# A two-layer graph GRU in fp32 on one core: row 0 split into two halves, 16 early two-layer tiles in place of 12, transposes written as products with the identity

## The chip, the core and the metric

One core of a Trainium2 chip (trn2) runs the whole program. The metric is the device time of one execution in microseconds. The kernel before takes 936.88 us (median of 3 runs, 936.68 to 937.49).

## What is computed

```python
h = jnp.maximum(_layernorm(x), 0.0)                    # x: (8192, 64)
def _ggc(x, adj, W, wih, whh, bih, bhh):
    m = adj @ (x @ W)                                  # adj: (8192, 8192), fp32
    gi, gh = m @ wih.T + bih, x @ whh.T + bhh
    r = sigmoid(i_r + h_r); z = sigmoid(i_z + h_z)     # thirds of gi and gh
    n = tanh(i_n + r * h_n)
    return (1.0 - z) * n + z * x
h1 = relu(_ggc(h, adj, W1, ...)); h2 = relu(_ggc(h1, adj, W2, ...))
out = x + h2
```

The cost is in the two products with `adj`, which has 268 MB. The products with `W` and `wih` are merged into one small matrix, so a layer multiplies `adj` by 64 columns of state.

## The kernel before

`adj` is cut into 16 x 16 tiles (i, j) of 512 x 512 (1 MB, four chunks of 128 source tokens by 512 target tokens). For each tile the state of column block j is the stationary operand and the tile is the moving one. `y` holds for each token the two states side by side: `Y1`, the input of layer 1 (h0), and `Y2`, the input of layer 2 (h1). h1 of block t exists only when row t of layer 1 is complete, so the rows are walked one after the other (loop `t`, list `TURN[t]`). There are five kinds of tiles:

- `one`: above the diagonal by 3 or more (91 tiles). Layer 1 only, `ahead_product`: four products with 64 stationary columns, chunks by turns into the lower and the upper 64 partitions of the accumulator, so two run side by side (`halves`, L387).
- held: (t, t) to (t, t+2), 45 tiles kept in `hold` until their h1 is there. Same products. Their second layer runs as `due_products` before entry 6 (`DUE_AT`) of a later turn.
- `two`: the 91 `one` tiles, loaded a second time for layer 2 (`late_products`, L387), spread over the later turns or left for the end (`LAST`).
- `both`: below the diagonal (108 tiles). Both layers from one load by Strassen's scheme in Winograd's form: 14 half-wide products on 256 columns (L415). Four sums of quarters by VectorE (`block_sum`, L671 to L679) and stationary differences by GpSimd (`column_terms`) come first.
- `fore`: 12 tiles below the diagonal, (15..11, 0), (15..12, 1), (15..13, 2), that are taken early, in turns 1 to 3, as soon as column j has its h1. Both layers by four plain products with 128 stationary columns (`fore_product`, L438). VectorE adds the result to `acc2` (`add_late`, L660).

Tiles that aren't held pass through a ring of 7 slots; SyncE issues all loads in the order of use, and the load of a tile waits until TensorE is done with the tile 7 back (`load_passing`, L280). So DMA runs at most 7 tiles ahead. 347 tiles are loaded in all.

At the end of row t comes a chain: VectorE joins the messages (`join_messages`, with one more addition, L692, for rows that have `fore` tiles; `join_second`, two operations, five for those rows), ScalarE moves 64 partitions of `up`, `messages` adds, TensorE makes the gates before entry 2 of the next turn (`GATES_AT`, L461 to L466), then sigmoid, tanh, blend, and before entry 5 (`TURN_AT`) TensorE transposes the new state (`turn_h1`, two `pe.transpose`, L482), from where ScalarE writes `Y2` (L611).

At the start x comes in six pieces (`PIECES`). VectorE and ScalarE make the layer norm piece by piece (L745 to L754: sum, mean, centre, then ScalarE's square, sum, ScalarE's root, reciprocal, product). GpSimd copies the result to a flat tile (L358), and after each tile of row 0 TensorE transposes one block of it (`turn_h0`, two `pe.transpose`, L476), which ScalarE stores in `hs` (L546). In row 0 tile (0, j) waits for the piece that holds block j.

Of the kernel before, what the change touches and what calls it, by code (L numbers as in the profile page):

```python
# [5 lines left out]
def adjacency_gru_two_layers(nc: bass.Bass, adj: bass.AP, x: bass.AP, x_feat: bass.AP, consts: bass.AP, out: bass.AP):  # L6
# [25 lines left out]
    PIECES = [(3, 4), (4, 6), (6, 9), (9, 13), (13, 16), (0, 3)]  # L32
    ORDER = [b for piece in PIECES for b in range(*piece)]
# [29 lines left out]
    GATES_AT, TURN_AT, DUE_AT = 2, 5, 6  # L63
# [9 lines left out]
    def count_tile(layer, i, j, through_ring):  # L73
        number[layer, i, j] = len(number) + 1
        if through_ring:
            passing[layer, i, j] = len(passing)
# [3 lines left out]
    FORE_AT = [[] for t in range(NB + 1)]  # L80
# [3 lines left out]
    EARLY = [tile for places in FORE_AT for place, tile in places]  # L84
    FORE_ROWS = sorted({tile[0] for tile in EARLY})

    TURN = []
    for t in range(NB + 1):  # L90
        single = [("one", t, j) for j in ahead(t)] + [("two", i, j) for i, j in AGAIN[t]]
        double = [("both", t, j) for j in range(t if t < NB else 0) if (t, j) not in EARLY]
# [9 lines left out]
        for place, tile in FORE_AT[t]:  # L102
            TURN[t].insert(place, ("fore",) + tile)

    for t in range(NB + 1):
        for n, (kind, i, j) in enumerate(TURN[t]):
            if n == DUE_AT and t < NB:
# [3 lines left out]
            if kind in ("two", "fore"):  # L111
                group[i, j] = len(group)
            count_tile(2 if kind == "two" else 1, i, j, True)
        if t < NB:
            for j in held(t):
                count_tile(1, t, j, False)
# [7 lines left out]
    doubles = [(i, j) for t in range(NB) for kind, i, j in TURN[t] if kind == "both"]  # L124
# [6 lines left out]
    for t in range(NB + 1):  # L131
        places = [n for n, (kind, i, j) in enumerate(TURN[t]) if kind == "both"]
        steps = [(p, k) for p in places for k in range(4)]
        SUMS_AT.append([[] for _ in TURN[t]])
        for n, (kind, i, j) in enumerate(TURN[t]):
            room = ROOM[kind] + (len(due(t)) if n == DUE_AT else 0)
            while steps:
# [4 lines left out]
                SUMS_AT[t][n].append((TURN[t][p][1:], k))  # L142
# [3 lines left out]
    def fores_before(t):  # L146

        return max([group[tile] + 1 for tile in EARLY if tile[0] == t], default=0)
# [6 lines left out]
    with ctx:  # L155
# [26 lines left out]
        eps = sb("eps", [P, 1])  # L182

# [16 lines left out]
        def gate_set(q):  # L200
            return q % 2 if q >= NB else 0

        def cat_of(q):
            return cat[q % 2 if q < NB else (q - NB) % CATS]

        def cat_freed(q):

            return q - 1 if q < NB + 2 else NB if q == NB + 2 else q - CATS + 1


        def quarters(tile):
            return tile[:, 0:2, 0:HB], tile[:, 2:4, 0:HB], tile[:, 0:2, HB:BLK], tile[:, 2:4, HB:BLK]

# [20 lines left out]
        h0_flat = sem("h0_flat")  # L234
# [40 lines left out]
        def _(sp):  # L275
            def load_passing(layer, i, j):
                n = passing[layer, i, j]
                if n >= RING:
                    sp.wait_ge(tile_done, freed_by[n - RING])
                sp.dma_start(ring[:, n % RING], adj[i, j]).then_inc(ring_in[n % RING], 16)  # L280
# [6 lines left out]
            for t in range(NB):  # L287
                for n, (kind, i, j) in enumerate(TURN[t]):
                    load_passing(2 if kind == "two" else 1, i, j)
                    if t == 0 and n + 1 < len(PIECES):  # L290
                        load_x(n + 1)
                    if t == 0 and n == 0:
                        sp.dma_start(cst[:, :], consts).then_inc(consts_in, 16)
                for j in held(t):
# [4 lines left out]
                    sp.dma_start(hold[:, s], adj[t, j]).then_inc(hold_in[s], 16)  # L299
            for kind, i, j in TURN[NB]:  # L300
                load_passing(2, i, j)
# [13 lines left out]
        def _(pool):  # L315
# [8 lines left out]
            def cat_state(q, row):  # L324
# [3 lines left out]
                pool.tensor_copy(cat_of(q)[LO, 0:HB], hs[LO, row, :]).then_inc(cat_lo, 1)  # L328

            def column_sum(j):  # L330
# [3 lines left out]
                pool.wait_ge(h1_kept, j + 1)  # L334
                pool.wait_ge(tile_done, max(n for (layer, i, col), n in number.items() if layer == 1 and col == j
                                            and (i <= j or (i, j) in EARLY)))
# [13 lines left out]
            def keep_state(t):  # L350
                pool.wait_ge(mix_ready, t + 1)
                pool.tensor_scalar(hs[:, t, :], mix[0], 0.0, None, ALU.max).then_inc(hs_kept, 1)  # L352
# [3 lines left out]
            for k, (b0, b1) in enumerate(PIECES):  # L356
                pool.wait_ge(h0_ready, k + 1)
                pool.tensor_copy(x_tok[:, b0 * C:b1 * C, :], y[:, b0:b1, :, Y1].rearrange("p b c d -> p (b c) d"))\  # L358
                    .then_inc(h0_flat, 1)
# [513 lines left out]
```

## Time and profile before

| | before |
|---|---|
| median of 3 runs | 936.88 us |
| the profiled execution | 936.61 us |
| its span (first to last instruction) | 934.8 us |
| TensorE busy | 911.9 us (98%) |
| VectorE busy | 610.4 us (65%) |
| GpSimd, ScalarE busy | 239.8 us (26%), 110.8 us (12%) |
| read from HBM | 368.58 MB, 397 GB/s over the span |
| granted TensorE clock, mean | 0.998 |

Busy time is the time in which an engine has an instruction running. Matmuls are pipelined and their ends are modelled, so a product's own length and the time that it adds to a stream differ; what a tile costs is read from the chain of waits, where the next tile begins. The slices of the page are 1/40 of the span, 23.4 us each.

### The profile page before, as it was taken

The page shows a single profiled execution, that of the slowest core. Times are in us where ns is not written, and L with a number is a line of the kernel's source. Part 1 is how long each engine was busy: PE and PEld are TensorE (multiplying, and loading weights), DVE is VectorE, ACT ScalarE, POOL GpSimd, SP SyncE. Part 2 cuts the span into 40 slices and gives each one's busy share as a digit, 9 for nine tenths or more (in the row PEclk, how much of TensorE's full clock was granted, in tenths as well). Part 3 has the DMA queues.
Part 4 walks back from the last instruction along what each step waited for, and adds up shares of the span by engine and source line. Part 5 has one row for each costly group of instructions (what it writes and reads, how often), then busy time and mean ns, then how long its engine had stood idle before and what let it go on. Part 6 is the DMA issues. An engine that isn't in the chain of part 4 may idle for free.

```text
span 934.8 us, 14387 instructions
## 1 busy us (share of the span) xinstructions
PE 911.9 (98%) x5876; PEld 418.5 (45%) x5876; DVE 610.4 (65%) x938; ACT 110.8 (12%) x239; POOL 239.8 (26%) x313
## 2 busy tenths in 40 slices
PE   6899999999999999999999999999999999999996
PEld 1223334344443535454453645546455464553332
DVE  5411414265374848585776958879687798886887
ACT  3220100000101010100001010010100101002553
POOL 1200202033141413141432414324143252441100
PEclk9999999999999999999999999999999999999999
DMA  9999999999999999999999999999999999999993
GB/s 361 421 422 421 421 421 421 421 420 422 420 421 421 416 420 399 422 383 423 388 410 418 364 422 388 407 409 363 422 386 408 407 385 389 354 404 422 382 371 124
DMA packets 53634, 371.62 MB, mean 398 GB/s; under 512 B 5952, under 2 KB 8128, under 8 KB 8896
## 3 DMA queue, kind: packets, MB, share of 16 engines
q1 hardware_dynamic: 53568, 370.70, 97.6%
q8 instruction: 46, 0.75, 0.3%
q14 instruction: 20, 0.16, 0.1%
HBM read 368.58 MB, written 2.10 MB: 397 GB/s over the span
## 4 chain that ended last, share of the span: by engine, by line
PE 91%; DMA 7%; DVE 1%; ACT 1%; issue 0%; DVEq 0%; ACTq 0%
PE low L415 35%; PE late L387 25%; PE up L387 21%; DMA ring<-adj_tiles 6%; PE late L438 5%; PE hr_ps L464 1%; PE hr_ps L461 1%; PE iz_ps L461 1%; PE up L461 1%; PE hr_ps L482 1%; PE up L464 0%; DMA hs<-x_tok 0%; PE hr_ps L476 0%; PE iz_ps L488 0%; ACT L588 0%
## 5 line engine op out<-in xcount | busy, mean ns | idle before, releaser
L387 PE MATMUL up<-ring,y 128*64 128x512 f32 x728 | 171.4, 607 | 12.6 <-DVE y L754 8.1
L387 PE MATMUL late<-ring,y 128*64 128x512 f32 x728 | 168.1, 596 | 0.8 <-DVE acc L660 0.8
L660 DVE TENSOR_TENSOR acc<-late,acc 128x512 f32<-128x512 f32 x135 | 92.7, 687 | 104.7 <-PE late L387 54.1
L415 PE MATMUL low<-ring,terms 128*64 128x256 f32 x864 | 157.5, 379 | 0.0
L346 POOL TENSOR_TENSOR terms<-y 128x256 f32<-128x256 f32 x108 | 92.5, 856 | 190.6 <-PE low L415 189.5
L671 DVE TENSOR_TENSOR sums<-ring 128x512 f32<-128x512 f32 x108 | 113.6, 1052 | 36.3 <-PE low L415 22.2
L415 PE MATMUL low<-ring,y 128*64 128x256 f32 x864 | 111.6, 379 | 0.0
L415 PE MATMUL low<-sums,y 128*64 128x256 f32 x864 | 111.6, 379 | 0.0
L415 PEld LDWEIGHTS low<-ring,terms 128*64 128x64 f32 x864 | 90.2, 137 | 46.7
L415 PE MATMUL low<-sums,terms 128*64 128x256 f32 x432 | 110.9, 379 | 0.0
L387 PEld LDWEIGHTS up<-ring,y 128*64 128x64 f32 x728 | 49.8, 138 | 107.6 <-issue 88.9
L679 DVE TENSOR_TENSOR sums<-ring,sums 128x512 f32<-128x512 f32 x108 | 87.8, 813 | 3.7
L673 DVE TENSOR_TENSOR ring<-ring 128x512 f32<-128x512 f32 x108 | 88.6, 821 | 0.0
L387 PEld LDWEIGHTS late<-ring,y 128*64 128x64 f32 x728 | 49.9, 137 | 86.3 <-issue 81.1
L348 POOL TENSOR_TENSOR terms<-y 128x128 f32<-128x128 f32 x108 | 87.7, 812 | 0.0
L352 POOL TENSOR_SCALAR hs<-mix_first 128x256 f32<-128x256 f32 x16 | 13.5, 845 | 285.8 <-DVE mix_first L770 285.8
L415 PEld LDWEIGHTS low<-ring,y 128*64 128x64 f32 x864 | 62.1, 137 | 51.6 <-issue 27.4
L387 PE MATMUL up<-hold,y 128*64 128x512 f32 x360 | 80.5, 593 | 1.5 <-DMA hold<-adj_tiles 1.5
L387 PE MATMUL late<-hold,y 128*64 128x512 f32 x360 | 80.4, 593 | 0.0
L676 DVE TENSOR_TENSOR sums<-ring,sums 128x512 f32<-128x512 f32 x108 | 77.1, 714 | 0.0
L415 PEld LDWEIGHTS low<-sums,y 128*64 128x64 f32 x864 | 62.1, 137 | 31.1
L576 ACT ACTIVATE joint<-low 128x256 f32<-128x256 f32 x15 | 5.7, 383 | 540.8 <-PE low L415 540.8
(114 smaller groups left out, 647.5 us busy)
## 6 DMA issues: line engine op xcount, KB each, us to landing
ring<-adj_tiles SPq DMA_DIRECT2D x302, 1024.0 KB, 12.0
hold<-adj_tiles SPq DMA_DIRECT2D x45, 1024.0 KB, 12.8
hold<-x_feat SPq DMA_DIRECT2D x2, 1024.0 KB, 11.9
out_feat<-hold SPq DMA_DIRECT2D x16, 128.0 KB, 5.4
hs<-x_tok SPq DMA_DIRECT2D x3, 384.0 KB, 14.1
cst<-consts SPq DMA_DIRECT2D x1, 518.0 KB, 6.8
hs<-x_tok SPq DMA_DIRECT2D x1, 512.0 KB, 11.7
hs<-x_tok SPq DMA_DIRECT2D x1, 256.0 KB, 5.7
```

Of the source, the lines that this page charges most:

```text
L346: pool.tensor_tensor(terms[:, m % 2, 1:3], t2.unsqueeze(1).to_broadcast([P, 2, 2, D]), y[:, j, :, Y2].rearrange("p (g u) d -> p g u d", g= ...
L348: pool.tensor_tensor(terms[:, m % 2, 0], b22, t2, ALU.subtract).then_inc(terms_ready, 1)
L352: pool.tensor_scalar(hs[:, t, :], mix[0], 0.0, None, ALU.max).then_inc(hs_kept, 1)
L387: last = pe.matmul(acc[half, :], st[:, c, cols], tile[:, c, :], start=first and c < 2, stop=True, skip_group_check=True)
L415: return pe.matmul(low[bank][half, part], st, moving, start=first, stop=True, skip_group_check=True)
L438: last = pe.matmul(late[g % 2][:, :], y[:, j, c, :], tile[:, c, :], start=c == 0, stop=True, skip_group_check=True)
L461: pe.matmul(bank[half, S_PART], cst[:, w[layer]], src[:, h * HB:(h + 1) * HB], start=True, stop=True, skip_group_check=True)
L660: dve.tensor_tensor(acc2[:, row, :], late[g % 2][:, :], acc2[:, row, :], ALU.add).then_inc(late_added, 1)
L671: dve.tensor_tensor(s3, a11, a21, ALU.subtract).then_inc(s3_ready, 1)
L673: dve.tensor_tensor(a21, a21, a22, ALU.add).then_inc(s1_ready, 1)
L676: dve.tensor_tensor(s2, a22, s3, ALU.subtract).then_inc(s2_ready, 1)
L679: dve.tensor_tensor(s4, a12, s2, ALU.subtract).then_inc(s4_ready, 1)
```

## The change

Row 0 of layer 1 is computed as two steps, `u = 0` and `u = 1`, for 256 target tokens each (`part_of`); from `u = 2` on a step is a whole row, row `u - 1` (`row_of`). The tiles of row 0 are loaded as two half tiles of 512 KB, each in a ring slot of its own, or as two shares of a held tile. The half tiles (0, 3), (0, 4) and (0, 5) of both halves come together at the start (`WITH_FIRST`); the rest of the second half comes in step 1. Each half has its own gates, its own transposition of h1 and 256 tokens of the state.

As h1 of the first 256 tokens of block 0 exists after step 0, the `fore` tiles of column 0 are cut into source halves of 512 KB: (15..8, 0), part 0 in step 1, part 1 in step 2. With (15..11, 1) and (15..13, 2) this makes 16 `fore` tiles; 104 `both` tiles remain. `fore_product` now has 64 stationary columns to a product, layer 2 into the lower and layer 1 into the upper 64 partitions.

`turn_h0` and `turn_h1` are ordinary products with the identity as the moving operand. `turn_h0` reads `y` itself, so GpSimd's copy (L358) goes; it takes two blocks at a time, 8 times, at listed places (`H0_AT`), into the banks of `low`. The layer norm drops one VectorE operation for each piece, sums the next piece while ScalarE squares, and loads ScalarE's table ahead of the first square. The pieces are cut anew, and x pieces 0 and 1 are issued ahead of the first tile. The host permutes rows and columns of block 0 to fit; the second layer of row 0 reads its tiles through a view (`joined`).

```diff
-    PIECES = [(3, 4), (4, 6), (6, 9), (9, 13), (13, 16), (0, 3)]
+    PIECES = [(3, 4), (4, 6), (6, 10), (10, 14), (14, 16), (0, 3)]
+    H0_AT = [{5: [4], 9: [6, 8], 13: [10], 15: [12], 16: [0]}, {1: [14], 6: [2]}]
...
+    U = NB + 1
+    def row_of(u):
+        return max(u - 1, 0)
+    def part_of(u):
+        return u if u < 2 else None
...
-    GATES_AT, TURN_AT, DUE_AT = 2, 5, 6
+    DUE_AT = 6
+    GATES_AT = [2, 3] + [2] * (U - 1)
+    BLEND_AT = [3, 5] + [3] * (U - 1)
+    TURN_AT = [5, 8] + [5] * (U - 1)
...
-    FORE_AT[1] = [(6, (15, 0)), (7, (14, 0)), (10, (13, 0)), (11, (12, 0)), (14, (11, 0))]
-    FORE_AT[2] = [(6, (15, 1)), (7, (14, 1)), (10, (13, 1)), (11, (12, 1))]
-    FORE_AT[3] = [(6, (15, 2)), (7, (14, 2)), (10, (13, 2))]
+    FORE_AT[1] = [(9, (15, 0, 0)), (10, (14, 0, 0)), (11, (13, 0, 0)), (12, (12, 0, 0)), (13, (11, 0, 0)), (14, (10, 0, 0)), (15, (9, 0, 0)), (16, (8, 0, 0))]
+    FORE_AT[2] = [(7, (15, 0, 1)), (8, (14, 0, 1)), (9, (13, 0, 1)), (10, (12, 0, 1)), (11, (11, 0, 1)), (12, (10, 0, 1)), (13, (9, 0, 1)), (14, (8, 0, 1))]
+    FORE_AT[3] = [(6, (15, 1, None)), (8, (14, 1, None)), (9, (13, 1, None)), (10, (12, 1, None)), (12, (11, 1, None))]
+    FORE_AT[4] = [(6, (15, 2, None)), (8, (14, 2, None)), (9, (13, 2, None))]
...
+    WITH_FIRST = [3, 4, 5]
...
+                if part is None:
+                    sp.dma_start(ring[:, n % RING], adj[i, j]).then_inc(ring_in[n % RING], 16)
+                else:
+                    sp.dma_start(ring[:, n % RING, 0:2], adj[i, j][:, 2 * part:2 * part + 2, :])\
+                        .then_inc(ring_in[n % RING], 16)
...
-                for c in range(C):
-                    last = pe.matmul(late[g % 2][:, :], y[:, j, c, :], tile[:, c, :], start=c == 0, stop=True,
-                                     skip_group_check=True)
+                for k, c in enumerate(range(C) if part is None else (2 * part, 2 * part + 1)):
+                    for half, state in ((LO, Y2), (HI, Y1)):
+                        last = pe.matmul(late[g % 2][half, :], y[:, j, c, state], tile[:, k, :], start=k == 0, stop=True,
+                                         skip_group_check=True)
...
+                    chunk = (lambda c: joined(tile, c)) if row == 0 else (lambda c: tile[:, c, :])
...
+            def turned(dst, st):
+                return pe.matmul(dst, st, cst[:, IDENT], start=True, stop=True, skip_group_check=True)
...
-                for k in range(2):
-                    last = pe.transpose(t_ps[:, k * P:(k + 1) * P], hs[:, b, k * P:(k + 1) * P], cst[:, IDENT])
+                for k in range(4):
+                    for h, half in enumerate((LO, HI)):
+                        last = turned(low[i % 2][half, k * P:(k + 1) * P], y[:, b + k // 2, k % 2 * 2 + h, Y1])
...
-            def turn_h1(t):
-                pe.wait_ge(mix_ready, t + 1)
-                for k in range(2):
-                    last = pe.transpose(t_ps[:, k * P:(k + 1) * P], mix[0][:, k * P:(k + 1) * P], cst[:, IDENT])
+            def turn_h1(u):
+                pe.wait_ge(mix_ready, u + 1)
+                for k in range(width(u) // P):
+                    for g, half in enumerate((LO, HI)):
+                        last = turned(t_ps[half, k * P:(k + 1) * P], mix[0][:, k * P + g * D:k * P + (g + 1) * D])
...
-                pool.tensor_copy(x_tok[:, b0 * C:b1 * C, :], y[:, b0:b1, :, Y1].rearrange("p b c d -> p (b c) d"))\
-                    .then_inc(h0_flat, 1)
...
+            act.activation(table_loaded[:, :], eps[:, :], ACT.Sqrt)
```

## Rows read from the trace of the kernel before

**Rows 1.** The page's slices: TensorE's busy tenths, and GB/s moved.
```profile
PE   6899999999999999999999999999999999999996
GB/s 361 421 422 421 421 421 421 421 420 422 420 421 421 416 420 399 422 383 423 388 410 418 364 422 388 407 409 363 422 386 408 407 385 389 354 404 422 382 371 124
```

**Rows 2.** Busy time by stretch: length, PE, PEld, DVE, ACT, POOL, PEclk, DMA share, GB/s.
```profile
0.00:8.00 8.00, 0.00 (x0) 0.00 (x0) 1.96 (x7) 3.28 (x4) 0.74 (x6) 1.00 0.73 242
8.00:20.00 12.00, 11.29 (x33) 3.39 (x34) 8.99 (x16) 3.22 (x7) 1.83 (x3) 1.00 1.02 424
20.00:120.00 100.00, 94.07 (x412) 32.82 (x414) 28.43 (x47) 16.65 (x36) 10.94 (x16) 1.00 1.01 421
120.00:840.00 720.00, 720.00 (x4890) 350.86 (x4888) 497.50 (x723) 46.33 (x106) 216.27 (x269) 1.00 1.00 405
```

**Rows 3.** Waits of TensorE up to 121 us: total us, times, longest.
```profile
PE up L387 <- DMA ring<-adj_tiles: 4.4, 14, 0.9
```

**Rows 4.** TensorE in order of time: start, us, operation, idle before; tiles (1, 5) and (2, 10).
```profile
56.33 1.94 PE L387 MATMUL up<-ring,y 128*64 128x512 f32 x8 [0.54 <-DMA ring<-adj_tiles]
...
118.64 1.94 PE L387 MATMUL up<-ring,y 128*64 128x512 f32 x8 [0.17 <-DMA ring<-adj_tiles]
```

**Rows 5.** The chain of waits in row 1: start, us, what.
```profile
69.94 7.06 PE late L438 x16
77.00 3.58 PE up L387 x16
...
91.23 3.63 PE late L438 x8
94.86 3.61 PE up L387 x16
```

**Rows 6.** The chain from the end of row 4 into row 5.
```profile
239.66 3.02 PE low L415 x28
242.68 8.58 PE up L387 x40
251.27 0.43 PE hr_ps L461 x4
...
252.72 5.30 PE up L387 x24
258.02 0.37 PE hr_ps L482 x2
258.39 1.87 PE up L387 x8
```

**Rows 7.** The slower of DMA's first stretches, columns as in rows 2 for TensorE alone.
```profile
6.00:8.00 2.00, 0.00 (x0) 1.00 0.95 302
```

**Rows 8.** The first 20 us in order of time.
```profile
2.92 0.42 DVE L745 TENSOR_REDUCE ln_stat<-hs 128x4 f32<-128x256 f32 x1 [2.92 <-DMA hs<-x_tok]
...
4.08 1.28 ACT L586 ACT_TABLE_LOAD   x1 [4.08 <-DVE hs L747]
...
8.13 3.68 PE L387 MATMUL up<-ring,y 128*64 128x512 f32 x8 [8.13 <-DVE y L754]
...
18.00 1.94 PE L387 MATMUL up<-ring,y 128*64 128x512 f32 x8
```

**Rows 9.** Groups by line and shape: busy us, mean ns of one.
```profile
L660 DVE TENSOR_TENSOR acc<-late,acc 128x512 f32<-128x512 f32 x135 | 92.7, 687 | 104.7 <-PE late L387 54.1 <-PE late L438 48.6 <-DVE left_m L820 0.2
...
L387 PEld LDWEIGHTS late<-ring,y 128*64 128x64 f32 x728 | 49.9, 137 | 86.3 <-issue 81.1 <-DVE acc L660 1.3
```

**Rows 10.** VectorE in order of time at the end of row 11, which has an early tile.
```profile
606.62 0.69 DVE L692 TENSOR_TENSOR left_m<-left_m,acc 64x512 f32<-64x512 f32 x1
...
609.99 0.69 DVE L716 TENSOR_TENSOR cat_pair<-cat_pair,m_up 64x512 f32<-64x512 f32 x1
```

**Rows 11.** The chain of waits at the same place.
```profile
610.88 1.72 PE late L387 x8
612.59 0.43 PE hr_ps L461 x4
```

More of the change, by code:

```diff
@@ L85, in adjacency_gru_two_layers, with key, count_tile @@
-    FORE_ROWS = sorted({tile[0] for tile in EARLY})
-    TURN = []
-    for t in range(NB + 1):
-        single = [("one", t, j) for j in ahead(t)] + [("two", i, j) for i, j in AGAIN[t]]
-        double = [("both", t, j) for j in range(t if t < NB else 0) if (t, j) not in EARLY]
+    def key(layer, i, j, part):
+        return (layer, i, j) if part is None else (layer, i, j, part)
+    def count_tile(layer, i, j, through_ring, part=None):
+        tile = key(layer, i, j, part)
+        number[tile] = len(number) + 1
+        if through_ring:
+            passing[tile] = len(passing)
@@ new lines, in adjacency_gru_two_layers @@
+    FORE_AT[4] = [(6, (15, 2, None)), (8, (14, 2, None)), (9, (13, 2, None))]
+    FORES = [tile for places in FORE_AT for place, tile in places]
+    EARLY = {tile[:2] for tile in FORES}
+    FORE_ROWS = sorted({tile[0] for tile in FORES})
+    WITH_FIRST = [3, 4, 5]
+    TURN = []
+    for u in range(U + 1):
+        t = row_of(u)
+        single = [("one", t, j, part_of(u)) for j in ahead(t) if u != 1 or j not in WITH_FIRST]
+        if u == 0:
+            for j in WITH_FIRST:
+                single.insert(single.index(("one", 0, j, 0)) + 1, ("one", 0, j, 1))
+        double = []
+        if u >= 2:
+            single += [("two", i, j, None) for i, j in AGAIN[t]]
+            double = [("both", t, j, None) for j in range(t if t < NB else 0) if (t, j) not in EARLY]
@@ L101, in adjacency_gru_two_layers @@
         TURN.append(order)
[L102 to L107, printed above, removed]
+        for place, tile in FORE_AT[u]:
+            TURN[u].insert(place, ("fore",) + tile)
+    for u in range(U + 1):
+        t = row_of(u)
+        for n, (kind, i, j, part) in enumerate(TURN[u]):
+            if n == DUE_AT and 2 <= u < U:
                 for r in due(t):
@@ L286, in _ @@
             load_x(0)
[L287 to L292, printed above, removed]
+            load_x(1)
+            for u in range(U):
+                t = row_of(u)
+                for n, (kind, i, j, part) in enumerate(TURN[u]):
+                    load_passing(2 if kind == "two" else 1, i, j, part)
+                    if u == 0 and n == 0:
                         sp.dma_start(cst[:, :], consts).then_inc(consts_in, 16)
+                    if u == 0 and n + 2 < len(PIECES):
+                        load_x(n + 2)
                 for j in held(t):
@@ L568, in tanh @@
                 act.wait_ge(n_pre_ready, q + 1)
[L569 removed]
+                col, gate = BIH.start + 3 * layer + 2, n_gate[gate_set(q)][:, 0:width(q)]
                 act.activation(gate, gate, ACT.Tanh, bias=cst[:, col:col + 1]).then_inc(n_ready, 1)
@@ L729, in candidate @@
                 dve.wait_ge(z_ready, q + 1)
-                dve.tensor_tensor(dst, iz[k][:, N_PART], dst, ALU.add).then_inc(n_pre_ready, 1)
+                dve.tensor_tensor(dst, iz[k][:, 0:n], dst, ALU.add).then_inc(n_pre_ready, 1)
             def blend(q, row):
-                k = gate_set(q)
+                k, n = gate_set(q), width(q)
+                cols = state_cols(q) if q < U else slice(0, HB)
                 dve.wait_ge(n_ready, q + 1)
                 dve.wait_ge(z_ready, q + 1)
-                step(dve.tensor_tensor(mix[k], hs[:, row, :], n_gate[k], ALU.subtract))
```

468 lines of the change are left out of this document (270 added, 198 removed).

## The prediction

> **What bounds the kernel now.** I read the page's slices first. TensorE is at nine tenths or more from the second or third slice to the last but one, and DMA moves 421 GB/s up to a third of the span and less, unevenly, after that [rows 1]. Two engines near their limit call for a cut by stages. From 20 to 120 us DMA runs at 421 GB/s without a break while TensorE is busy 94 of 100 us; from 120 to 840 us TensorE is busy 720 of 720 us and DMA falls to 405 GB/s [rows 2]. So the first stage waits for bytes, and the second for products. The waits say where the one becomes the other: 14 waits for a ring tile up to 121 us [rows 3], the last before tile (2, 10), which TensorE starts at 118.64 [rows 4]. Behind it every product adds its own length to the end.
>
> That gives the rule for the sum. End = (arrival of the last tile that TensorE waits for) + (TensorE's work from there on). Tile (1, 5), the 18th load, starts at 56.33 and tile (2, 10), the 43rd, at 118.64 [rows 4]: 25 loads in 62.31 us, 2.49 us each. A tile that is taken before the hand-over costs 2.49 us of arrival and takes its products out of the work behind. Worth doing only for tiles whose products last longer than that.
>
> **What tiles cost TensorE.** One layer: 8.58 us for 5, so 1.716. `both`: 3.02. Gates 1.45 and the transposition 0.37, and the first tile behind each is 0.15 longer: 5.30 for three tiles against 5.15, and 1.87 against 1.716 [rows 6]. So a gate is 1.60 and a transposition 0.52. Two `fore` tiles take 7.06, with 0.15 behind them (3.58 for two tiles against 3.43): 7.21. One alone takes 3.63 and 0.18: 3.81 [rows 5].
>
> **The change, by parts.**
>
> *Load order up to (2, 10).* Row 0 is 16 tiles in either version. Row 1 was 12 `one`, 5 `fore`, 1 `both`, 3 held. Now steps 1 and 2 take 16 half `fore` tiles, 8 full ones, so 3 more. Tile (2, 10) is the 46th load: arrival + 3 x 2.49 = **+7.47 us**, at 126.1, if DMA doesn't pause.
>
> *Work behind (2, 10).* `both` 107 before, 103 after (104 less (1, 0)): -4 x 3.02 = -12.08. `fore` before: three pairs and a single, 3 x 7.21 + 3.81 = 25.44. After: 5 in column 1, 3 in column 2. Each is 8 products of 64 columns side by side, the form of `one` twice over: 2 x 1.716 = 3.43, and nothing behind it, as the shape is that of the tiles around it. 8 x 3.43 = 27.46, so **+2.02**. At worst the form stays as dear as now, 3.60 each: +3.4. Together **-10.06**, at worst -8.7.
>
> *Transpositions.* 15 lie behind (2, 10). Four products with 128 moving columns two by two are an eighth of a tile's streaming, 4 x 128 against 4 x 512 columns, so 0.43, and without the 0.09 around them a saving of 0.09. But each is two instructions with a weight load of 0.137 [rows 9], and four such loads in a row on each half of the array are 0.55: then nothing is saved. I take 0.05: 15 x 0.05 = **-0.75**, bounds -1.4 and +0.5.
>
> A rule bears on the last two parts. The Trainium skill, TensorEngine Tiling (Array Packing), Key Properties, says that changing the tiling mode, unlike changing the tile, drains TensorE. The 0.15 us behind gates, transpositions and 128-column tiles agrees with it. By the rule alone the whole 0.09 would go each time, and the sum would be 0.6 us lower.
>
> *Row 0's second layer through `joined`.* 16 tiles with the moving operand in runs of 128. The trace has no such view; the nearest is the 256-column quarters of `both`, 3.02 / 14 = 0.216 for a product, against 1.716 / 8 = 0.2145 for the same columns in full runs: 1%. Zero to 16 x 0.02 = +0.3; I take 0.
>
> *The start.* Sooner, not later: ScalarE's table load of 1.28 at 4.08 moves under the load of x, and one VectorE step goes, so the first product starts at about 6.3 instead of 8.13 [rows 8]. That gains nothing by itself: DMA's bytes set the pace up to (2, 10), and they are the same. The same holds for GpSimd's copies and for the 16 small transpositions that become 8 larger ones. They count only as slack. How much is there? The 7th half tile has 3.67 MB of tiles and 2.63 MB of x and constants before its end. At 242 GB/s up to 8 us and 424 from there [rows 2] that is 18.3 us, and about 1.4 more until TensorE sees it: 19.7. From there step 0 has 13 half tiles of 0.86 and five double transpositions of about 1.0 (half a tile's products in weight loads): 16.2, so it ends at about 35.9. The 20th half tile, (0, 6) of the second half, is the 10th full load: 118.64 - 33 x 2.49 = 36.5. In time. From there to 126.1, 89.6 us, TensorE has: 13 half tiles 11.2, 8 `fore` 27.5, 15 tiles of row 1 25.7, (1, 0) 3.0 and some 1.5 of waiting for its block sums, the due tile 1.7, five tiles of row 2 8.6, gates 3.6, transpositions 3.1: 85.9. Some 3.5 us of slack, of which perhaps 3 are usable.
>
> *Chain of the first half.* Its gates stand before entry 3, the transposition before entry 8: five half tiles, 5 x 1.25 = 6.2 us, for sigmoid, tanh and the blend on half the columns. On full columns the chain now fits into the three tiles between gates and transposition, 5.30 us, with no gap before the latter [rows 6]. `messages`, VectorE's adds and the chain queue behind each other in the same order as before. If the transposition is late, TensorE stands, first at the cost of the slack. The new waits of `turn_h0` for ScalarE's store of the block pair two back hold up half tiles on TensorE in the same way; on ScalarE the stores stand between the squares of the layer norm, 8 where there were 16. GpSimd's `column_sum` moves behind the terms of the first `both` tiles in turns with early tiles; those `both` tiles stand at the end of the turn. Eight half `fore` tiles add 8 VectorE additions of 0.69 [rows 9] at one per 1.72 us, beside the products.
>
> *Rows 8 to 10* become rows with early tiles: 0.69 more in the join, and `join_second` with five operations. Row 11 is such a row now: its addition (L692) is at 606.62, `messages` ends at 610.7, and the gates start at 612.59 right behind the tile that starts at 610.88, with no gap [rows 10, 11]. Nothing.
>
> *SyncE* issues 24 more loads, queued 7 ahead; the issue isn't on the path.
>
> **Sum.** +7.47 - 10.06 - 0.75 = -3.3 us. The profiled execution took 936.61 with a span of 934.8, so 1.8 lie around the span: span 931.5, execution 933.3. The median is 0.27 above the profiled execution: **933.6 us**, -0.36%. Its own range: with the dear `fore` form and no cheaper transposition 936.2, with all savings 932.6 and a little less if a wait goes that I don't see: 932 to 936.
>
> **Rivals.**
>
> *A: TensorE falls behind before (2, 10).* More than 3 us late, it no longer waits for tiles, and each further us is one at the end. For it: the first tile took 3.68 us against 1.94 for the same at 18.00 [rows 8], though the granted clock is 1.00 (2.4 GHz) from 8 to 20 us [rows 2]; the first half tiles will be slow too, and two chains now stand where one was. Against it: the first product comes 1.8 us sooner, and the slack has to be used up first. 6 us late: 3 are lost, 936.6, no change.
>
> *B, the other side: half tiles load slower.* 48 half loads carry 24 tiles, 59.8 us at full rate. The lowest rate of DMA at work in the trace is 302 GB/s, from 6 to 8 us, when x, constants and the first tiles mix [rows 7]. At that rate 59.8 x (421 / 302 - 1) = 23.6 us come on top: 957. It decides from 2.4% of loss (no gain by measure) and makes the kernel slower from 8.6%. A pause of DMA works alike: seven slots of half tiles hold 8.7 us of work instead of 17.4. Against it: from 8 to 20 us x pieces of three and four blocks, 384 and 512 KB, passed through the same queue, and the rate was 424 [rows 2].
>
> The Trainium skill, DMA: Bandwidth & Descriptors, Measured, has the rule to batch transfers to 1 MiB or more for 75% of peak. It speaks against the change; the 424 GB/s over 8 to 20 us disagrees for a queue that is never empty. By the rule the time would go the way of rival B.
>
> *C: the change does what it says, but rows 8 to 10 wait for the longer join.* One addition of 0.69 and three more operations of no more than that [rows 10], 2.8 us each row, 8.3 in all: 941.9. Against it stands row 11.
>
> **How the numbers follow.** Forecast 0.64, A 0.17, B 0.10, C 0.05; 0.04 for a gain beyond 932, from waits that I don't see. What a measurement of this kernel can tell from no change is about 0.2%, 1.9 us: faster is below 935.0, slower above 938.8. The forecast lies below 935.0 but for its dear end (0.06 of 0.64), A does up to a lateness of 4.4 us (0.04 of 0.17). Faster 0.58 + 0.04 + 0.04 = 0.66; slower is most of B and C and the end of A: 0.16; the same 0.18. The range takes in A, half of C and the near end of B: 931.0 to 939.2.
>
> **What would show it.** In the trace after: the last wait for a ring tile before (2, 10) at about 126 us, 126 - 840 without a wait of TensorE; DMA at 421 GB/s from 20 to 120 us; no 0.15 us behind `fore` tiles, 3.43 for one; first products near 6.3 us, first `fore` near 47 instead of 70. Wrong would be: a last wait much earlier than 126 us (A), under 415 GB/s up to 120 us (B), idle TensorE ahead of the gates of rows 8 to 10 (C), or `joined` tiles longer than 1.75 us.

## The result, and the profile after

Timed in eight runs each, the kernel after takes 940.22 us (938.48 to 941.33) and the kernel before 936.93 (936.54 to 937.81). The ratio is 1.0031, interval 1.002 to 1.0042: slower by 0.31%, where -0.36% was forecast. The profiled execution took 940.48 with a span of 938.7, against 936.61 and 934.8.

The slices of the page after, in GB/s, answer to [rows 1]:

```profile
GB/s 344 409 396 379 423 421 421 420 422 420 420 421 420 420 410 415 407 421 397 422 384 420 375 424 386 408 420 361 422 372 407 417 381 393 347 403 420 391 372 126
```

The first four slices were 361, 421, 422 and 421; now they are 344, 409, 396 and 379. The stretches of the kernel after, cut where the rate changes, answer to [rows 2] (columns: length, TensorE busy and its instructions, granted clock, DMA share, GB/s):

```profile
0.00:8.00 8.00, 0.61 (x4) 1.00 0.69 212
8.00:20.00 12.00, 10.13 (x48) 1.00 1.03 413
20.00:52.00 32.00, 31.05 (x340) 1.00 1.03 409
52.00:60.00 8.00, 8.00 (x40) 1.00 0.99 357
60.00:84.00 24.00, 21.99 (x130) 1.00 1.02 418
84.00:96.00 12.00, 12.00 (x58) 1.00 0.95 342
96.00:120.00 24.00, 21.02 (x108) 1.00 1.01 423
120.00:240.00 120.00, 118.56 (x664) 1.00 1.01 421
240.00:840.00 600.00, 599.50 (x4307) 1.00 1.00 403
```

Three kinds of loss stand here. The start is lower (212 against 242 up to 8 us). From 20 to 52 us, while half tiles are loaded, DMA is full (share 1.03) and yet moves 409 GB/s instead of 421. And two slumps, 357 and 342 GB/s, stand at 52 to 60 and 84 to 96 us, where the half tiles of column 0 come. In the second the DMA engines are at 0.95 instead of 1.03, so part of it is idle time.

What this does to TensorE is seen in its waits in the kernel after (engine, line, releaser: total, times, longest), against [rows 3]:

```profile
PE up L460 <- DMA ring<-adj_tiles: 15.1, 15, 7.4
PE late L460 <- DVE acc L782: 1.3, 2, 0.8
```

and in its timeline (start, length, instructions; in brackets the idle time ahead and its releaser), against [rows 4]:

```profile
7.39 1.97 PE L460 MATMUL up<-ring,y 128*64 128x256 f32 x8 [7.39 <-DMA ring<-adj_tiles]
...
130.25 1.94 PE L460 MATMUL up<-ring,y 128*64 128x512 f32 x8 [0.48 <-DMA ring<-adj_tiles]
...
132.73 1.94 PE L460 MATMUL up<-ring,y 128*64 128x512 f32 x8
```

The first product waits for its tile and not for the layer norm. The last line is tile (2, 10), at 132.73: the hand-over from bytes to products is 14.09 us later than before, not 7.47. TensorE doesn't wait for (2, 10) itself here; its last wait is for the tile ahead of it, (2, 9), at 130.25, which is also 14.09 us later than in the kernel before:

```profile
116.16 1.94 PE L387 MATMUL up<-ring,y 128*64 128x512 f32 x8 [0.48 <-DMA ring<-adj_tiles]
```

The chain of waits of the kernel after, against [rows 4 to 6], has the price of each part and the last gates, where the sum ends; it is cut to the pieces used below:

```profile
50.21 13.97 PE late L527 x64
...
143.25 10.30 PE late L527 x48
...
155.27 3.43 PE late L527 x16
158.70 5.15 PE up L460 x24
...
273.99 0.44 PE hr_ps L562 x8
274.43 1.72 PE up L460 x8
...
929.85 1.08 PE up L551 x8
```

Three whole `fore` tiles take 10.30, one 3.43, and the three tiles behind it take their bare length, 5.15. A transposition takes 0.44, and the tile behind it 1.72. The last gates stand at 929.85. In the chain of the kernel before they are here:

```profile
925.97 1.08 PE up L461 x8
```

**Where the 3.9 us of span went.** Arrival: 132.73 - 118.64 = +14.09. Work from there to the last gates: 797.12 (929.85 - 132.73) against 807.33 (925.97 - 118.64) = -10.21. Sum +3.88, and the spans differ by 3.9. The forecast had +7.47 and -10.81. So of the miss of 7.2 us (a span of 938.7, forecast 931.5) all but 0.6 stands before tile (2, 10).

**How the late 6.6 us lie.** A stretch at a lower rate loses (421 - rate) / 421 of its length. 20 to 52 us: 0.9. 52 to 60: 1.2. 60 to 84: 0.2. 84 to 96: 2.25. From 0 to 20 the two versions differ by 0.9 (212 and 413 against 242 and 424). Together 5.45. Some 1.1 us are not in this list. A control run of the kernel before (x8, below) has (2, 10) 0.6 us later than the profiled one, so a difference of that size can be scatter. The bytes point at something else too. By the stretches above, 51.2 MB had been moved when (2, 9) started, and all loads up to it, with x and the constants, have 49.8; in the kernel before it was 47.5 against 46.7. So about 0.55 MB more of later tiles, 1.3 us at 421 GB/s by this estimate, had come ahead of a tile that TensorE waited for. Why is open.

### The profile page after: what moved, and what is told of

Read it like the earlier page. It is cut to its first block, busy times and chain, and to the rows that moved or that the text cites. A ratio compares the mean times of both kernels' runs of the same rounds, so it can differ in the third digit from the quotient of the medians.

```text
span 938.7 us, 15242 instructions
## 1 busy us (share of the span) xinstructions
PE 913.2 (97%) x6260; PEld 432.9 (46%) x6260; DVE 606.6 (65%) x946; ACT 109.9 (12%) x237; POOL 229.4 (24%) x304
## 4 chain that ended last, share of the span: by engine, by line
PE 87%; DMA 10%; DVE 1%; issue 0%; SPq 0%; ACT 0%; DVEq 0%
PE low L502 33%; PE late L460 24%; PE up L460 20%; DMA ring<-adj_tiles 10%; PE late L527 6%; PE hr_ps L554 1%; PE hr_ps L551 1%; PE iz_ps L551 1%; PE up L551 1%; PE hr_ps L562 1%; PE up L554 0%; PE low L562 0%; DVE acc L782 0%; PE iz_ps L585 0%; SPq L348 0%
## 5 line engine op out<-in xcount | busy, mean ns | idle before, releaser
L460 PE MATMUL up<-ring,y 128*64 128x512 f32 (+1 forms) x832 | 173.4, 554 | 15.4 <-DMA ring<-adj_tiles 15.1
L782 DVE TENSOR_TENSOR acc<-late,acc 128x512 f32<-128x512 f32 x147 | 101.1, 688 | 108.5 <-PE late L460 55.4
L502 PE MATMUL low<-ring,terms 128*64 128x256 f32 x832 | 151.7, 379 | 0.0
L793 DVE TENSOR_TENSOR sums<-ring 128x512 f32<-128x512 f32 x104 | 107.5, 1034 | 50.0 <-DMA ring<-adj_tiles 25.2
L417 POOL TENSOR_TENSOR terms<-y 128x256 f32<-128x256 f32 x104 | 88.0, 846 | 187.5 <-PE low L502 186.5
L460 PEld LDWEIGHTS up<-ring,y 128*64 128x64 f32 x832 | 59.2, 141 | 109.3 <-issue 82.1
L502 PE MATMUL low<-sums,terms 128*64 128x256 f32 x416 | 106.8, 379 | 0.0
L423 POOL TENSOR_SCALAR hs<-mix_first 128x256 f32<-128x256 f32 (+1 forms) x17 | 13.7, 807 | 328.2 <-DVE mix_first L907 328.2
L801 DVE TENSOR_TENSOR sums<-ring,sums 128x512 f32<-128x512 f32 x104 | 82.9, 797 | 3.6
L502 PEld LDWEIGHTS low<-ring,y 128*64 128x64 f32 x832 | 59.8, 137 | 51.4 <-issue 28.3
L460 PE MATMUL up<-hold,y 128*64 128x512 f32 (+1 forms) x384 | 80.6, 566 | 0.4 <-DMA hold<-adj_tiles 0.4
L798 DVE TENSOR_TENSOR sums<-ring,sums 128x512 f32<-128x512 f32 x104 | 73.7, 709 | 0.0
## 6 DMA issues: line engine op xcount, KB each, us to landing
ring<-adj_tiles SPq DMA_DIRECT2D x281, 1024.0 KB, 11.6
```

The source lines that it names most:

```text
L417: pool.tensor_tensor(terms[:, m % 2, 1:3], t2.unsqueeze(1).to_broadcast([P, 2, 2, D]), y[:, j, :, Y2].rearrange("p (g u) d -> p g u d", g= ...
L423: pool.tensor_scalar(hs[:, row_of(u), state_cols(u)], mix[0][:, 0:width(u)], 0.0, None, ALU.max)\
L460: last = pe.matmul(acc[half], st[:, c, cols], chunk(c), start=first and c < 2, stop=True, skip_group_check=True)
L502: return pe.matmul(low[bank][half, part], st, moving, start=first, stop=True, skip_group_check=True)
L782: dve.tensor_tensor(acc2[:, row, :], late[g % 2][:, :], acc2[:, row, :], ALU.add).then_inc(late_added, 1)
L793: dve.tensor_tensor(s3, a11, a21, ALU.subtract).then_inc(s3_ready, 1)
```

## Experiments

Every ratio is to the kernel before, timed beside it on the same chip; places in the trace, such as the start of tile (2, 10), are from one profiled execution each. The theories: the loads of half tiles are slow because a ring slot that holds half a tile makes the ring shorter (slots); because of where the halves lie in HBM (addresses); because of their form, 512 KB and runs of 4 KB for each partition where a whole tile has 8 KB (form). And two questions about the rest: what the new forms of the products are worth without the halves, and whether the start costs anything.

### x1: two half tiles in one ring slot

On the kernel after, so that 7 slots hold 14 half tiles; a semaphore for each half slot:

```diff
-                n = passing[tile]
-                if n >= RING:
-                    sp.wait_ge(tile_done, freed_by[n - RING])
+                slot, half = spot[tile]
+                if needs[tile]:
+                    sp.wait_ge(tile_done, needs[tile])
...
-                    sp.dma_start(ring[:, n % RING, 0:2], adj[i, j][:, 2 * part:2 * part + 2, :])\
-                        .then_inc(ring_in[n % RING], 16)
+                    sp.dma_start(ring[:, slot, 2 * half:2 * half + 2], adj[i, j][:, 2 * part:2 * part + 2, :])\
+                        .then_inc(ring_in[slot][half], 16)
...
```

> The kernel after, but two half tiles share one ring slot, so that the seven slots hold 14 half tiles and 7 MB stay in flight. Theory S (DMA ran dry because the ring counts tiles, not bytes): DMA moves 400 GB/s or more from 84 to 96 us, where it moved 364, 289 and 373, and from 56 to 60, where it moved 320; tile (2, 10) starts 2.5 to 3.5 us sooner than at 132.73; the time falls by about 3 us, to 937. Theory A (TensorE is behind before the hand-over): DMA pauses elsewhere, (2, 10) starts within 0.5 us of 132.7, the time stays at 940. Theory R (half loads are slow by themselves) leaves 407 to 412 GB/s from 20 to 52 us in either case.

Measured: 939.98 us (938.92 to 940.77), ratio 1.0025 (1.0015 to 1.0034), against 1.0031 for the change: not told apart. Tile (2, 10) starts at 132.08, only 0.65 sooner, about the size of the scatter. So neither the 2.5 to 3.5 us nor the 3 us of theory S came. The stretches of this kernel at the two slumps:

```profile
52.00:60.00 8.00, 8.00 (x40) 1.00 1.00 354
84.00:96.00 12.00, 12.00 (x58) 1.00 1.02 392
```

The second slump shrinks from 342 to 392, and DMA is busy again there (1.02); the first stays, though the ring holds twice as many half tiles. The slots are one cause of the second slump alone.

### x2 and x3: the form of the loads, in the kernel before

x2 loads each ring tile as two DMAs of 512 KB, nothing else; held tiles stay whole. x3 keeps one DMA of 1 MB, but every tile is stored as two halves, so that a partition's 8 KB come as two runs of 4 KB (held tiles too):

```diff
-                sp.dma_start(ring[:, n % RING], adj[i, j]).then_inc(ring_in[n % RING], 16)
+                for h in (slice(0, 2), slice(2, 4)):
+                    sp.dma_start(ring[:, n % RING, h], adj[i, j][:, h, :]).then_inc(ring_in[n % RING], 16)
...
```

```diff
-                sp.dma_start(ring[:, n % RING], adj[i, j]).then_inc(ring_in[n % RING], 16)
+                sp.dma_start(ring[:, n % RING].rearrange("p (u c) n -> p u (c n)", u=2),
+                             adj[i, j].rearrange("u p c n -> p u (c n)")).then_inc(ring_in[n % RING], 16)
...
```

> The kernel before, but each of the 302 ring tiles is loaded by two DMAs of 512 KB into the same slot; held tiles stay whole. Theory R (a load of 512 KB with 4 KB to a partition runs at 409 to 410 GB/s where a whole one runs at 421): 20 to 120 us falls from 421 to about 411 GB/s, tile (2, 10) starts some 2.5 us later than at 118.64, and the time rises by about 2.5 us, to 939.5. If the 409 came from the mix with x or from the ring alone: 421 GB/s as before, and the time within 0.5 us of before.

> The kernel before, one DMA of 1 MB to a tile as before, but the tile lies in HBM as two halves, so that each partition gets two runs of 4 KB in place of one of 8 KB; held tiles too. If the length of the run sets the rate: 409 to 411 GB/s from 20 to 120 us and a time of some 940 us (43 loads of 2.49 us, 2.8% longer, is 3 us). If the number of DMAs does: 421 GB/s and the time of before within 0.5 us.

Measured: x2 948.99 us, ratio 1.012 (1.0105 to 1.0136); x3 949.09 us, ratio 1.0123 (1.0106 to 1.014). Stretches of x2, then of x3:

```profile
20.00:52.00 32.00, 26.65 (x118) 1.00 1.02 412
```

```profile
20.00:52.00 32.00, 26.22 (x116) 1.00 1.03 409
...
240.00:840.00 600.00, 594.04 (x4196) 1.00 1.01 396
```

One DMA or two makes no difference; runs of 4 KB instead of 8 KB take DMA from 421 to 409 GB/s, with its engines full. The packet records agree: from 20 to 52 us a packet takes 163 ns for 4 KB in the mean (x3) and 314 for 8 KB (the kernel before), so two short ones are 4% longer. This is the 409 of the kernel after from 20 to 52 us. The Trainium skill, DMA: Bandwidth & Descriptors, Measured, has the rule to batch to 1 MiB or more for 75% of peak, for DMAs that GpSimd issues. Here, with loads from SyncE, 512 KB loads in a full queue come within about 3% of 421 GB/s, and a 1 MB load with the same runs is no better, so the size of the transfer isn't what counts here; the run for each partition is.

The time rose by far more than the arrival, and by far more than the 2.5 to 3 us expected. In x3 tile (2, 10) starts at

```profile
121.37 1.94 PE L389 MATMUL up<-ring,y 128*64 128x512 f32 x8 [0.26 <-DMA ring<-adj_tiles]
```

2.73 us later, near what 43 loads make that are 2.9% longer (43 x 2.49 x 0.029 = 3.1). But the kernel is 11.6 us slower, and the span of the profiled execution 13.0. Of the rest, 6.3 us are waits of TensorE for VectorE's adds behind the hand-over (waits of x3; the kernel before has 0.8 us of these):

```profile
PE late L389 <- DVE acc L662: 7.1, 11, 1.2
```

Another 1.4 us are waits for tiles behind (2, 10); some 2.6 were not followed up. TensorE's busy time from 240 to 840 us is 594.04 of 600 in x3, 600.00 before. So "Behind it every product adds its own length to the end", the rule of the prediction's sum, does not hold once DMA is at 409 GB/s.

### x5, x6 and x8: the addresses

The rows of `adj` are stored 17 MB apart instead of 16, with a tile row of 17 tiles of which one is never read. x5 does it to the kernel after, x6 to x1, x8 to the kernel before as the control:

```diff
-    adj_tiles = np.empty((NB, NB, P, C, BLK), adj.dtype)
+    adj_tiles = np.zeros((NB, NB + 1, P, C, BLK), adj.dtype)
...
-        adj_tiles[i] = adj[i].transpose(1, 4, 3, 2, 0).reshape(NB, P, C, BLK)
+        adj_tiles[i, :NB] = adj[i].transpose(1, 4, 3, 2, 0).reshape(NB, P, C, BLK)
...
```

> The kernel after with one more, unused tile at the end of each row of tiles in HBM, so that the early tiles (15, 0) to (8, 0) lie 17 MB apart and not 16. Theory H (eight loads in a row at a stride of 16 MB slow each other in HBM; DMA is busy there, 0.99 and 0.95, but moves 357 and 342 GB/s): 395 GB/s or more from 52 to 60 us, 375 or more from 84 to 96, tile (2, 10) some 2 us sooner than 132.7, the time at 938.5. Theory S (the ring runs dry): the rates of 52 to 60 and 84 to 96 us as before within 15 GB/s, and the time within 0.7 us of 940.2.

> Both: padded rows of tiles in HBM, and two half tiles to a ring slot. If the two causes add up (H and S): 405 GB/s or more in both stretches, tile (2, 10) near 129.5, which leaves the 409 GB/s of half loads and a slower start; the time 937 to 937.5, the same as before. If H is false: as with half slots alone, 354 and 392 GB/s and 940.0.

> The kernel before with padded rows of tiles in HBM, a control: its early tiles come two by two with others between them and 421 GB/s stands from 20 to 120 us, so by theory H nothing changes there, and the time is within 0.7 us of before. A rival, that the padding itself moves the rate: other rates from 20 to 120 us.

Measured: x5 938.13 us, ratio 1.0007 (0.9997 to 1.0016), wholly below that of the change. x6 937.42, ratio 1.0002 (0.9993 to 1.001). x8 937.21, ratio 0.9999 (0.999 to 1.0008): in the kernel before, which loads whole tiles, the addresses change nothing. Its tile (2, 10), 0.57 us later than in [rows 4], gives the scatter:

```profile
119.21 1.94 PE L387 MATMUL up<-ring,y 128*64 128x512 f32 x8 [0.17 <-DMA ring<-adj_tiles]
```

The two slumps in x5:

```profile
52.00:60.00 8.00, 8.00 (x40) 1.00 1.03 410
84.00:96.00 12.00, 12.00 (x60) 1.00 1.00 377
```

in x6:

```profile
52.00:60.00 8.00, 8.00 (x40) 1.00 1.03 409
84.00:96.00 12.00, 12.00 (x58) 1.00 1.02 416
```

and tile (2, 10) in the timelines of x5, then of x6:

```profile
130.44 1.94 PE L460 MATMUL up<-ring,y 128*64 128x512 f32 x8
```

```profile
129.21 1.94 PE L471 MATMUL up<-ring,y 128*64 128x512 f32 x8
```

The first slump is one of addresses: padding alone lifts it from 357 to 410. The second is one of addresses and slots: 342, with either one 377 or 392, with both 416. In x5 the DMA engines are at 1.00 there, near the 1.03 of a full queue, and yet move only 377; so what the slots add is not idle time alone, and how it comes about is open. Padding brings (2, 10) 2.3 us forward, the half slots 1.2 more (0.65 without padding), each with a scatter of some 0.6. That x6 is faster than x5 is not shown (the intervals overlap).

The Trainium skill, DMA: Bandwidth & Descriptors, Latency and other measured facts, tells of HBM copies whose partitions' rows lie 4 or 8 MiB apart, that run at about half rate, and of a padded pitch that restores it. The 357 and 410 GB/s of this case go the same way, with a smaller loss, and for successive loads 16 MB apart: inside one load the partitions here are 8 KB apart. So it is a neighbouring case that the page does not state. I had not weighed it.

### x7: column 0 by whole tiles

On the kernel after, the eight early tiles of column 0 are taken whole in step 2, not by halves in steps 1 and 2. Row 0's 32 half loads stay:

```diff
-    FORE_AT[1] = [(9, (15, 0, 0)), (10, (14, 0, 0)), (11, (13, 0, 0)), (12, (12, 0, 0)), (13, (11, 0, 0)), (14, (10, 0, 0)), (15, (9, 0, 0)), (16, (8, 0, 0))]
-    FORE_AT[2] = [(7, (15, 0, 1)), (8, (14, 0, 1)), (9, (13, 0, 1)), (10, (12, 0, 1)), (11, (11, 0, 1)), (12, (10, 0, 1)), (13, (9, 0, 1)), (14, (8, 0, 1))]
+    FORE_AT[2] = [(7 + k, (15 - k, 0, None)) for k in range(8)]
```

> The kernel after, with row 0 in halves as it is, but the eight early tiles of column 0 loaded whole and taken in step 2, none in step 1. 32 half loads remain of 48 (row 0 alone). Theory R with H and S, that the halves of column 0 cost 8 x 2.49 x 2.9% = 0.6 us and two slumps of 3 us together: the first slump is gone, the early tiles run on full DMA rate but in one block of 27 us of products against 20 us of loads, so tile (2, 10) starts near 130 and the time is 938 to 939. Theory A, that TensorE needs the early products in step 1 to keep up: TensorE has no wait for a tile behind (1, 10), and the time is 941 or more.

Measured: 936.67 us (935.96 to 937.76), ratio 0.9994 (0.9985 to 1.0003): 1.3 us better than expected, 3.55 us (by the ratios 0.37%) better than the change, and not told apart from the kernel before. Its stretches, and its tile (2, 10):

```profile
20.00:52.00 32.00, 30.41 (x346) 1.00 1.03 409
52.00:60.00 8.00, 5.69 (x36) 1.00 1.02 425
60.00:84.00 24.00, 22.75 (x120) 1.00 1.01 420
84.00:96.00 12.00, 12.00 (x60) 1.00 1.01 421
96.00:120.00 24.00, 24.00 (x128) 1.00 1.01 421
```

```profile
128.93 1.89 PE L459 MATMUL up<-ring,y 128*64 128x512 f32 x8
```

The same tiles, at the same 16 MB from one to the next, load at 420 to 425 GB/s when they are whole. So the distance alone doesn't make a slump; distance and half loads together do. From 84 us on TensorE no longer waits for bytes up to (2, 10), and still starts it at 128.93, 2.8 us after the 126.1 of the forecast: here TensorE is behind, as in rival A. It has no early products in step 1 and waits for bytes up to 84 us, so whether the change itself would have kept its slack at a full 421 GB/s is not told by this run.

### x9: the start

On x6, x and the constants are issued in the order of the kernel before, the next piece of x behind the first tiles:

```diff
-            load_x(1)
...
+                    if u == 0 and n + 1 < len(PIECES):
+                        load_x(n + 1)
...
-                    if u == 0 and n + 2 < len(PIECES):
-                        load_x(n + 2)
```

> The kernel after with padded rows of tiles and half slots, and x and constants issued in the order of before (x piece 0, first tile, piece 1, constants) in place of both pieces first. Theory: the order makes DMA's start slow, 216 GB/s up to 8 us against 242 before: with the old order 235 GB/s or more, tile (2, 10) 0.4 to 0.6 us sooner than 129.2, the time 0.5 us lower, 937.0. The rival: it is the half tiles themselves and the start stays at 216 or below.

Measured: 937.08 us, ratio 0.9997 (0.9988 to 1.0006), not told apart from x6. From 0 to 8 us it moves 198 GB/s, less than x6's 216, so the new order is not what lowered the start; tile (2, 10) at 128.44 is 0.77 sooner, which the scatter of 0.6 nearly covers. What lowered the start is open.

### x4, y1, y2 and y3: the forms without the halves

x4 is the kernel before with the 64-column `fore` products and the identity products of `turn_h1` alone:

```diff
-                    last = pe.matmul(late[g % 2][:, :], y[:, j, c, :], tile[:, c, :], start=c == 0, stop=True,
-                                     skip_group_check=True)
+                    for half, state in ((LO, Y2), (HI, Y1)):
+                        last = pe.matmul(late[g % 2][half, :], y[:, j, c, state], tile[:, c, :], start=c == 0, stop=True,
+                                         skip_group_check=True)
...
-                    last = pe.transpose(t_ps[:, k * P:(k + 1) * P], mix[0][:, k * P:(k + 1) * P], cst[:, IDENT])
+                    for g, half in enumerate((LO, HI)):
+                        last = pe.matmul(t_ps[half, k * P:(k + 1) * P], mix[0][:, k * P + g * D:k * P + (g + 1) * D],
+                                         cst[:, IDENT], start=True, stop=True, skip_group_check=True)
```

y2 adds (10, 0) to x4's early tiles, y1 (10, 0) and (11, 1); y3 is x4 with VectorE's additions to `acc2` ahead of the block sums that stood between them:

```diff
-    FORE_AT[1] = [(6, (15, 0)), (7, (14, 0)), (10, (13, 0)), (11, (12, 0)), (14, (11, 0))]
+    FORE_AT[1] = [(6, (15, 0)), (7, (14, 0)), (10, (13, 0)), (11, (12, 0)), (14, (11, 0)), (16, (10, 0))]
```

```diff
-                            for tile, k in place[:1]:
-                                block_sum(*tile, k)
-                            place = place[1:]
```

> The kernel before with two edits of the change alone: early tiles by products with 64 stationary columns in either half of the array, and turn_h1 as products with the identity. No row halves, no half loads, 12 early tiles. By the work terms of the prediction: an early tile 3.43 in place of 3.53 to 3.63, nothing behind it, a transposition 0.44 in place of 0.52 us; behind tile (2, 10) 7 early tiles give 1.4 and 15 transpositions 1.2 us. The hand-over at (2, 10) stays at 118.6, and the next candidate, (3, 11), is only 0.2 us from it, so some 0.5 of it is lost there: 2 us faster, 935.0. A rival, that the gain is all given back to DMA: within 0.5 us of 936.9.

> The kernel before with the two cheaper forms (64-column early tiles, transposition by products), whole tiles throughout, and two more early tiles: (10, 0) in turn 1 and (11, 1) in turn 2, 14 in all. By the sum of the prediction each costs 2.49 us of arrival at the hand-over and takes 3.02 us of products out of the work behind it, a gain of 0.5 us each as long as TensorE has slack before (2, 10): with the 1.1 us that the forms alone gave, 935.0 against 937.1. Theory D (DMA's lead over TensorE is thin all the way to some 450 us, so that what TensorE saves it waits for elsewhere): 936, the same as with the forms alone, with more waits of VectorE for ring tiles than the 21.8 us there.

> The same with one more early tile, (10, 0) in turn 1, 13 in all. By the sum: halfway, 935.5. Theory D: 936, as with the forms alone.

> The kernel before with the two cheaper forms, and at the due tiles VectorE adds all late results before it starts the block sums of the next `both` tile, where it took turns. Theory D says that the forms' saving is lost because VectorE, waiting for a ring tile inside a block sum, holds up the adds for which the due products wait (0.90 us at 263.86 and 0.51 at 452.61): those waits go, and the time falls by up to 1.4 us against the forms alone, to 935.0 or less. The rival: the sums are then late themselves, TensorE waits for them in the `both` tiles, one `both` in each of 12 rows by up to 1 us, and the time rises to 940 or more.

Measured: x4 936.51 us, ratio 0.9988 (0.998 to 0.9997); y1 936.36, 0.9988 (0.9979 to 0.9997); y2 936.04, 0.9989 (0.998 to 0.9998); y3 936.98, 0.9993 (0.9984 to 1.0001). The forms give 1.1 us (0.3 to 1.9), about half of the 2 that were expected, and more early tiles show no gain on top. The chain of waits of x4 shows where the other half went:

```profile
242.08 17.28 DMA ring<-adj_tiles
...
259.38 0.69 DVE sums L674
...
263.13 0.69 DVE acc L663
...
263.86 1.94 PE late L387 x8
```

TensorE got faster, DMA did not: a `both` tile lands late for VectorE's block sums, its addition to `acc2` (L663) queues behind them, and the due product of TensorE waits for that. Such waits of TensorE come to 2.1 us in x4, 0.8 before. VectorE's waits for ring tiles say the same, in x4:

```profile
DVE sums L674 <- DMA ring<-adj_tiles: 21.8, 14, 3.6
```

It was 13.5 us before. y3 was to remove these waits by the order of the adds, and did not; they stay (waits of y3):

```profile
PE late L387 <- DVE acc L663: 2.5, 3, 1.2
```

But y3 does not part the landing from the order. In its trace the tile in question lands at 259.83, against 259.38 in x4, and all four of its block sums still stand ahead of the first addition, at 263.66, as in x4; only what comes behind that addition was moved. So that the late landing alone is to blame is argued, not shown.

For y1 theory D expected more waits of VectorE for ring tiles than x4's 21.8 us; it has 19.4 (y2: 23.7). What y1 has besides, and the theory did not, are waits of TensorE for GpSimd. `column_sum` changes the column's state, so it waits for the column's last early tile, and the terms of the first `both` tile come behind it. With an early tile added at the end of the turn they come too late, twice, once of it behind (2, 10):

```profile
154.71 0.86 PE L415 MATMUL low<-ring,terms 128*64 128x256 f32 x5 [1.12 <-POOL terms L348]
```

That one wait is as long as the 1.0 us that two more early tiles were to give, so y1 says nothing for theory D by itself; y2 has one such wait, of 1.0 us, ahead of (2, 10). x4, y1 and y2 are the only versions whose intervals lie below the kernel before, by 0.12%; they are not told apart, and y3 is not told from the kernel before.

## Why the prediction was wrong, point by point

**The failed step: arrival "+7.47 us, at 126.1, if DMA doesn't pause".** It measured +14.09. The count was right, three loads more. The price was not: 3 x 2.49 us priced every load by its bytes alone, so that a half load cost half of 2.49 us whatever its form and address ("DMA's bytes set the pace up to (2, 10), and they are the same", as the part on the start has it). By the experiments the 6.6 us are about: addresses 2.3 (x5), slots 1.2 (x6 against x5), runs of 4 KB 1.7 (24 tiles' worth of half loads at 2.9%, x3), the start 0.9 (by the stretches, untested but for the order), and some 0.5 that these leave. The shares are estimates: each is read from one execution with a scatter of 0.6, and the start's 0.9 holds some 0.3 of short runs, from 8 to 20 us. That addresses, slots and runs each take part is shown by the rates.

**Rival B named this and was under-weighted.** It was to decide from 2.4% of loss on the 59.8 us of half loads and to make the kernel slower from 8.6%. The loss is 6.6 us, 11%. At a chance of 0.10 it was too rare, and its price, 957, hung on 302 GB/s, a rate of the first microseconds. What spoke against it, 424 GB/s from 8 to 20 us with smaller x pieces in the queue, mixed them with whole tiles; it was no measurement of half loads. The two mechanisms of B are both there: a slower load (addresses, runs) and a shorter ring (slots), the latter in the second slump alone.

**The work behind (2, 10) was right, in part by luck.** Forecast -10.06 - 0.75 = -10.81, measured -10.21, but it holds two misses that cancel in part. The terms: `fore` is 3.43 with nothing behind it, as taken. The transposition is 0.44 with nothing behind it, where 0.52 stood: 0.08 each, 1.2 in all, near the upper bound of 1.4 and more than the 0.05 each that I took. (The prediction calls it an eighth of a tile's streaming; its own 0.43, and 4 x 128 against 4 x 512, are a quarter.) The Trainium skill, TensorEngine Tiling (Array Packing), Key Properties, says that a change of tiling mode drains TensorE; both agree with it: the 0.15 us went once the shapes around were the same. That makes -12.08 + 2.02 - 1.2 = -11.26, so 1.05 came back. Half of it is one more wait of TensorE for an addition of VectorE (1.3 us of them, before 0.8); the other half was not found. The new wait in the chain of waits of the kernel after, 0.5 us:

```profile
665.47 15.33 DMA ring<-adj_tiles
...
684.57 0.69 DVE acc L782
...
685.30 3.65 PE late L460 x16
```

It is the pattern of x4: a late tile, then VectorE's addition, then the due product. I had written "126 - 840 without a wait of TensorE".

**The `joined` view** was taken at nothing: the first, tile (0, 0), takes 1.72 us from 82.04 until the next tile starts, and no longer one shows.

**The start.** First products were forecast at 6.3 and the first `fore` at 47; they are at 7.39 and 50.21. The layer norm is no longer what the first product waits for, but the first tile lands later than I took. It was right that this is slack: though TensorE is busy for 31.05 of 32 us from 20 to 52, it is the later waits for bytes that set (2, 10).

**Rival A** (TensorE behind) did not decide: TensorE waits for tiles up to 130.25. In x7 it did: there TensorE is busy throughout from 84 us to (2, 10). **Rival C**: TensorE has no wait of this kind; its only idle time ahead of gates is the 0.3 us of the last row, as before.

**The model of one hand-over.** Arrival plus work adds up to the span, as it must when both are read from one trace; as a forecast of a saving it is too simple. DMA is at 402 to 405 GB/s behind the hand-over, and the most that whole tiles reach here is 421 or a little more, some 4% on top; a saving of TensorE is met by tiles that come late for VectorE (x4, y2) and by GpSimd's terms (y1), and 2.9% off DMA's rate costs 11.6 us and not 3 (x3).

## What to carry to other kernels

Before cutting a load in two, look at what stays contiguous for each partition and at how far apart the cut loads lie in memory, and don't put "the same bytes" into the sum: the price of the cut has to be read from loads of that form, alone in the queue. A ring counted in slots gets shorter when a slot holds half a tile. Where two engines stand within a few per cent of their limits, a saving on one is worth what the other has to spare; here 1.1 us of 2, as x4 measured it.

## What the runs showed that I had not expected

- With the queue full, runs of 4 KB for each partition move 409 GB/s and runs of 8 KB 421 (x3 against [rows 2]), whether the DMA has 512 KB or 1 MB (x2, 412 with the held tiles whole).
- In the stretches with half loads of tiles that lie 16 MB apart the rate falls to 357 and 342 GB/s; at 17 MB with half slots it is 409 and 416 (x6), and whole tiles at 16 MB show no loss (x7, 420 to 425). Why it takes both is open; a half stored as one piece of 512 KB, 16 MB apart, was not tried.
- A transposition as products with the identity takes 0.44 us in this stream where `pe.transpose` took 0.37 and 0.15 behind it.
- Two early tiles more make TensorE wait for GpSimd's terms (y1: 2.2 us in two waits, where x4 shows none), a third engine that no sum of the prediction had.
